# Expert routing by scattered rows: each expert slot in DRAM holds the whole token row and its token number

### Which function is being tuned?

```python
logits = x @ gate_w.T                       # 2048 tokens, 64 experts
w, sel = jax.lax.top_k(softmax(logits), 8)  # each token goes to 8 experts
w = w / jnp.sum(w, axis=-1, keepdims=True)
pos = jnp.sum(jnp.cumsum(oh, axis=0) * oh, axis=-1) - 1
valid = pos < CAP                           # CAP = 64 slots an expert
xin = zeros((E, CAP + 1, H)).at[eid, slot].set(x[tok])
h = silu(einsum('ech,ehi->eci', inp, wg)) * einsum('ech,ehi->eci', inp, wu)
out = einsum('eci,eih->ech', h, wd)
y = zeros((T, H)).at[tok].add(g)            # g: out of the slot, times w
```

### What does the change do?

The normalised row, the 64 weights and the token number (as a float) stand side by side in `XR`, which is the source of the eight indirect scatters; they write 321 floats a slot into `sent`. The table `slots`, the plain store to `routed`, the load of the table and the gathers go. The experts' rows are loaded plainly, from SP's queue. `sent` is first filled with a blank row, 4096 rows of 1,284 bytes. The wait that guards `XR` against being overwritten is now one on the scatters; the last two sequences have places of their own.

```diff
-        XR = sb("XR", [128, 2, XW])
+        XR = sb("XR", [128, 4, XT])
...
-        slots = nc.dram_tensor("slots", (128 * NPE, 1), i32, kind="Internal").ap()
-        routed = nc.dram_tensor("routed", (B * S, XW), fp32, kind="Internal").ap()
+        sent = nc.dram_tensor("sent", (128 * NPE, XT), fp32, kind="Internal").ap()
...
+        def room(b, u):
+
+            return b + 4 - B if isinstance(b, int) and b >= B - 2 else u
...
-            sp.wait_ge(none_ready, 1)
-            sp.dma_start(slots.rearrange("(s n) o -> s (n o)", s=128), none[:, :]).then_inc(cleared, 16)
...
+            slots = sent.rearrange("(s n) w -> s n w", s=128)
+            sp.wait_ge(blank_ready, 1)
+            sp.dma_start(slots, XG[:, 0:1, :].to_broadcast([128, NPE, XT])).then_inc(cleared, 16)
...
-                    sp.wait_ge(row_ready, i * 2 + u + 1)
-                    sp.dma_start(routed[bass.ds((i * 2 + u) * S, S), :], XR[:, u, :]).then_inc(row_stored[u], 16)
...
-            sp.dma_start(GI[:, :], slots.rearrange("(s n) o -> s (n o)", s=128)).then_inc(gi_ready, 16)
+            for r in range(RING):
+                sp.dma_start(XG[:, r, :], slots[:, r:r + 1, :].rearrange("p o w -> p (o w)")).then_inc(gathered[r], 16)
+
+            def rows_in(j, r):
+
+                sp.wait_ge(xg_psum, j + 1 - RING)
+                sp.wait_ge(h_ready, j + 1 - RING)
+                sp.dma_start(XG[:, r, :], slots[:, bass.ds(j, 1), :].rearrange("p o w -> p (o w)")
+                             ).then_inc(gathered[r], 16)
 
             with sp.Fori(0, NPE // RING - 1) as i:
                 for v in range(RING):
+                    rows_in(i * RING + v + RING, v)
                     sp.wait_ge(os_ready, i * RING + v + 1)
...
             def route_normed(b, u):
                 dve.wait_ge(rstd2_ready, b + 1)
 
-                since(dve, row_stored[u], b * 8 - 8 * u)
-                nc.vector.tensor_scalar(XR[:, u, 0:D], X[:, b, :], mv[:, 2, 0:1], rstd[:, 2, :],
+                if not (isinstance(b, int) and b >= B - 2):
+                    since(dve, scattered[u], b * 64 - 64 * u)
+                nc.vector.tensor_scalar(XR[:, room(b, u), 0:D], X[:, b, :], mv[:, 2, 0:1], rstd[:, 2, :],
                                         ALU.subtract, ALU.mult).then_inc(rn_ready, 1)
...
+                nc.vector.tensor_scalar(SI[:, bass.ds(j, 1)] if not isinstance(j, int) else SI[:, j:j + 1],
+                                        XG[:, v, XW:XT], CO[:, C_HALF:C_HALF + 1], None, ALU.add)
...
             def scatter(b, u, half):
 
+                r = room(b, u)
                 if half == 0:
                     pool.wait_ge(idx_ready, b + 1)
 
-                    since(pool, scattered[u], b * 64 - 64 * u)
+                    if not (isinstance(b, int) and b >= B - 2):
+                        since(pool, scattered[u], b * 64 - 64 * u)
                     hold(pool)
-                    nc.gpsimd.tensor_copy(tok[:, u, :], TOK[:, bass.ds(b, 1)])
-                    ch.link(nc.gpsimd.tensor_copy(where[:, u, :], IDX[:, b, :]))
+                    nc.gpsimd.tensor_copy(XR[:, r, XW:XT], TOK[:, bass.ds(b, 1)]).then_inc(tok_ready, 1)
+                    ch.link(nc.gpsimd.tensor_copy(where[:, r, :], IDX[:, b, :]))
+                    pool.wait_ge(tok_ready, b + 1)
+                    hold(pool)
+                    pool.wait_ge(row_ready, b + 1)
                     hold(pool)
                 for k in range(TOPK // 2 * half, TOPK // 2 * (half + 1)):
                     nc.gpsimd.indirect_dma_start(
-                        slots, bass.IndirectOffsetOnAxis(ap=where[:, u, k:k + 1], axis=0), tok[:, u, :], None,
+                        sent, bass.IndirectOffsetOnAxis(ap=where[:, r, k:k + 1], axis=0), XR[:, r, :], None,
                         bounds_check=E * CAP - 1, oob_is_err=False).then_inc(scattered[u], 16)
...
-            pool.wait_ge(gi_ready, 16)
-            pool.wait_ge(row_stored[0], B // 2 * 16)
-            pool.wait_ge(row_stored[1], B // 2 * 16)
-            pool.wait_ge(blank_ready, 1)
-
-            def gather(j):
-
-                if j >= RING:
-                    pool.wait_ge(xg_psum, j + 1 - RING)
-                    pool.wait_ge(h_ready, j + 1 - RING)
-                    hold(pool)
-                nc.gpsimd.indirect_dma_start(
-                    XG[:, j % RING, :], None, routed, bass.IndirectOffsetOnAxis(ap=GI[:, j:j + 1], axis=0),
-                    bounds_check=B * S - 1, oob_is_err=False).then_inc(gathered[j % RING], 16)
```

More of the change, by code:

```diff
@@ L30 @@
 XW = D + E
+XT = XW + 1
 YR = B * S + CAP
@@ L131, in build @@
         TOK = sb("TOK", [128, B], i32)
[L132 to L135, removed]
+        where = sb("where", [128, 4, 8], i32)
         SI = sb("SI", [128, NPE], i32)
-        XG = sb("XG", [128, RING, XW])
+        XG = sb("XG", [128, RING, XT])
         XGT = sb("XGT", [128, 2, 2, 128])
@@ L221, in build @@
         logit_read = sem("logit_read"); scattered = [sem("scattered0"), sem("scattered1")]
-        none_ready = sem("none_ready"); cleared = sem("cleared")
+        cleared = sem("cleared")
         top_ready = sem("top_ready"); ex_ready = sem("ex_ready"); sel_ready = sem("sel_ready")
         place_psum = sem("place_psum"); place_read = sem("place_read")
-        row_ready = sem("row_ready"); row_stored = [sem("row_stored0"), sem("row_stored1")]
-        gi_ready = sem("gi_ready"); gathered = [sem(f"gathered{r}") for r in range(RING)]
+        row_ready = sem("row_ready"); tok_ready = sem("tok_ready")
+        gathered = [sem(f"gathered{r}") for r in range(RING)]
         xg_psum = sem("xg_psum"); xg_ready = sem("xg_ready"); gu_psum = sem("gu_psum")
@@ L230, in build @@
         added = [sem("added0"), sem("added1")]; zero_ready = sem("zero_ready"); blank_ready = sem("blank_ready")
-        sum_begun = sem("sum_begun"); si_ready = sem("si_ready"); idx_ready = sem("idx_ready")
+        sum_begun = sem("sum_begun"); idx_ready = sem("idx_ready")
         parts_ready = sem("parts_ready"); kz_ready = sem("kz_ready"); select_ready = sem("select_ready")
@@ L494, in route_rows @@
                 for c in range(2):
-                    last = nc.tensor.transpose(bank[7][:, c * 128:c * 128 + 128], XR[:, u, c * 128:c * 128 + 128],
+                    last = nc.tensor.transpose(bank[7][:, c * 128:c * 128 + 128], XR[:, room(b, u), c * 128:c * 128 + 128],
                                                identf)
@@ L814, in _ @@
             nc.vector.memset(W2F[:, (FT - 1) * D:FT * D], 0.0).then_inc(w2_cleared, 1)
-            nc.vector.tensor_copy(none[:, :], CO[:, C_NONE:C_NONE + 1].to_broadcast([128, NPE])).then_inc(none_ready, 1)
-            nc.vector.memset(XG[:, :, :], 0.0).then_inc(blank_ready, 1)
+            link(nc.vector.memset(XG[:, 0, :], 0.0))
+            nc.vector.tensor_copy(XG[:, 0, XW:XT], CO[:, C_NONE:C_NONE + 1]).then_inc(blank_ready, 1)
             nc.vector.memset(ones[:, :], 1.0)
@@ L928, in weigh @@
                 link(nc.vector.reciprocal(lsum[:, u, :], lsum[:, u, :]))
-                nc.vector.tensor_scalar(XR[:, u, D:XW], ex[:, u, :], lsum[:, u, :], None,
+                nc.vector.tensor_scalar(XR[:, room(b, u), D:XW], ex[:, u, :], lsum[:, u, :], None,
                                         ALU.mult).then_inc(row_ready, 1)
@@ L1036, in expert_body @@
                 slots_out(i, v)
-            dve.wait_ge(gi_ready, 16)
-            nc.vector.tensor_tensor(SI[:, :], GI[:, :], CO[:, C_HALF:C_HALF + 1].to_broadcast([128, NPE]),
-                                    ALU.add).then_inc(si_ready, 1)
             dve.wait_ge(att_psum, B)
@@ L1623, in add @@
                     bounds_check=2 * YR - 1, oob_is_err=True, compute_op=ALU.add).then_inc(added[j % 2], 16)
-            for j in range(RING):
-                gather(j)
-            pool.wait_ge(si_ready, 1)
             pool.wait_ge(sum_begun, (2 + B) * 16)
             for j in range(NPE):
-                if j + RING < NPE:
-                    gather(j + RING)
                 add(j)
```

### What did one profiled run look like?

How to read it: one execution, slowest core, us unless ns; L and a number is a source line. 1 busy time by engine, 2 the same in 40 slices (tenths; PEclk the granted TensorE clock), 3 DMA queues, 4 the chain that set the end, 5 groups by cost and what they waited for, 6 DMA issues and landing times.

```text
span 809.3 us, 14480 instructions
## 1 busy us (share of the span) xinstructions
PE 647.5 (80%) x3986; PEld 425.6 (53%) x3986; DVE 490.7 (61%) x1402; ACT 431.6 (53%) x1284; POOL 335.7 (41%) x430
## 2 busy tenths in 40 slices
PE   4988899999999997820577576189999999987786
PEld 3867678878887785420233233135444444434554
DVE  5236557887788877440333333366777776658995
ACT  1444465456645664100233332248888888866786
POOL 6011013776777656556577776521221220001210
PEclk9999899999999999665678987559999999999998
DMA  9589000000000000010599997520101100000000
GB/s 303 173 259 360 9 8 16 16 15 29 15 15 15 23 22 16 15 39 1 145 237 245 248 242 155 142 79 27 53 28 52 52 0 0 1 1 14 26 32 33
DMA packets 48630, 63.98 MB, mean 79 GB/s; under 512 B 10257, under 2 KB 38225, under 8 KB 48465
## 3 DMA queue, kind: packets, MB, share of 16 engines
q1 hardware_dynamic: 38352, 54.02, 20.6%
q0 software_dynamic: 10240, 9.52, 7.0%
HBM read 45.86 MB, written 17.65 MB: 78 GB/s over the span
## 4 chain that ended last, share of the span: by engine, by line
PE 48%; issue 17%; ACT 11%; DMA 10%; DVE 7%; POOL 6%; DVEq 0%; POOLq 0%; ACTq 0%; SPq 0%
PE PS L439 8%; PE PS L450 6%; PE PS L487 5%; DMA XG<-routed,GI 5%; PE PS L673 4%; PE PS L475 4%; DMA summed<-OS,SI 4%; PE PS L668 4%; PE PS L652 3%; PE PS L465 3%; POOL slots L1558 2%; ACT WGU L1420 2%; ACT FA L1449 2%; PE PS L696 1%; PE PS L572 1%
## 5 line engine op out<-in xcount | busy, mean ns | idle before, releaser
L1558 POOL DMA_INDIRECT slots<-tok,where x128 | 128.8, 1006 | 48.0 <-issue 34.2
L1540 POOL TENSOR_TENSOR rstd<-veps,negroot 128x1 f32<-128x1 f32 x48 | 29.4, 612 | 238.5 <-DVE veps L1105 128.1
L1063 DVE TENSOR_REDUCE nm<-PS 128x8 f32<-128x1024 f32 x64 | 78.3, 1224 | 40.5 <-PE PS L652 40.4
L1438 ACT ACTIVATE P<-PS 128x512 f32<-128x512 f32 x128 | 75.0, 599 | 34.4 <-PE PS L673 33.1
L1323 ACT ACTIVATE P<-PS,nmx 128x128 f32<-128x128 f32 x256 | 90.1, 383 | 5.4 <-DVE nmx L895 5.0
L439 PE MATMUL PS<-xnT,NV 128*128 128x128 f32 x512 | 66.2, 292 | 7.4 <-ACT BD L1308 7.4
L439 PEld LDWEIGHTS PS<-xnT,NV 128*128 128x128 f32 x512 | 65.5, 208 | 9.2 <-ACT xnT L1304 8.6
L561 PE MATMUL PS<-CO,XG 128*128 128x128 f32 x64 | 17.0, 357 | 60.4 <-DMA XG<-routed,GI 60.4
L1621 POOL DMA_INDIRECT summed<-OS,SI x32 | 51.0, 1592 | 24.3 <-DVE OS L1030 9.4
L450 PE MATMUL PS<-BD,MID 128*128 128x256 f32 x256 | 60.2, 379 | 0.0
L487 PE MATMUL PS<-NV,MID 128*128 128x256 f32 x256 | 59.0, 384 | 0.0
(11 more groups left out here) (195 smaller groups left out, 1421.6 us busy)
## 6 DMA issues: line engine op xcount, KB each, us to landing
WGU<-wgu SPq DMA_DIRECT2D x32, 384.0 KB, 4.2
NV<-summed SPq DMA_DIRECT2D x32, 256.0 KB, 3.0
WD<-wd SPq DMA_DIRECT2D x32, 192.0 KB, 5.0
FA<-fold_a SPq DMA_DIRECT2D x8, 576.0 KB, 3.8
summed<-YS SPq DMA_DIRECT2D x1, 4224.0 KB
FB<-fold_b SPq DMA_DIRECT2D x8, 384.0 KB, 3.1
routed<-XR SPq DMA_DIRECT2D x16, 160.0 KB, 1.8
summed<-YS SPq DMA_DIRECT2D x1, 2176.0 KB
```

What stands on the lines that cost most here:

```text
L1063: nc.vector.tensor_reduce(nm[:, g * KV:g * KV + KV], PS[:, g % 2 * 2:g % 2 * 2 + 2, :].rearrange("p a (k t) -> p (a k) t", t=128), AX.X, A ...
L1438: nc.scalar.activation(PE1[:, kv, :], bank[4 + kv % 2], ACT.Exp, scale=SCALE1).then_inc(e_ready, 1)
L1558: nc.gpsimd.indirect_dma_start(slots, bass.IndirectOffsetOnAxis(ap=where[:, u, k:k + 1], axis=0), tok[:, u, :], None, bounds_check=E * CAP ...
```

### How long did it take before?

| | before |
|---|---|
| median of 3 runs | 803.12 us (801.89 to 805.41) |
| profiled execution, its own time | 811.15 us |
| its span | 809.3 us |
| PE, DVE, ACT, POOL busy | 80%, 61%, 53%, 41% |
| 80 to 340 us (first attention): PE, DVE, POOL busy | 240.36, 190.65, 144.25 us of 260 |
| 340 to 400 us: PE busy, granted clock | 19.40 us of 60, 0.60 |
| 404 to 485 us (experts): PE busy, DMA share, clock | 55.58 us of 81, 0.96, 0.84 |

### What was expected?

The prediction took TensorE to bound the first attention, busy for 240.36 of 260 us. It summed 803 + 112 (wait) + 36 (slow clock) - 6 (gains) = 945 us, and predicted 942 us, between 905 and 978.

### Did it help?

The kernel now needs 11.8% more time.

The changed kernel takes 902.07 us (median of 4 runs, 897.43 to 904.75) against 804.26 us before: 1.118 times as long, 95% interval 1.113 to 1.123. The forecast was 942 us, between 905 and 978.

What follows compares the result with a forecast made beforehand.

Steps and rivals of the forecast that it cites:

- That the new wait binds, and in 12 turns: First attention: the router normalisation waits until all eight scatters of the sequence two earlier have landed, in sequences 2 to 13.
- That the normalisation moves by 9.3 us: First attention: the last four scatters land at about 283.2 us, the normalisation stood at 273.87; 9.3 us a turn, 112 us.
- That PE comes out of the wait at half clock, at 3 us a turn: First attention, after the wait: PE is granted 0.50 for 6 us, doing about 3 us less work; 36 us in all.
- The seam between routing and experts, 3.5 us less: Between routing and experts: table load (1.69 us) and a gather's issue go, first rows come plainly; about 3.5 us less.
- The experts, 3 us less: In the experts: DMA engines, 0.96 busy before, carry the same bytes; 3 us gained for the shorter POOL queue.
- The sum: Whole kernel: 803 + 112 + 36 - 6 = 945 us, though the prediction named 942 us.

### Why the prediction named the right wait and came out 40 us too high

The forecast was 942 us, between 905 and 978; the kernel took 902.07. Two terms of its sum were too large, and these are the steps that failed: the length of the wait (9.3 us a turn forecast, 7.4 measured) and the slow restart of PE behind it (3 us a turn forecast, 1.55 measured). A third, the gain in the experts, was too small. The terms as the forecast rounded them add up to 945 us; for the 942 it named it gave no reason.

**The main cause** is one wait. The changed kernel keeps a sequence's normalised row in place until its scatters have landed, in a place that the sequence two later overwrites. Half of those scatters are issued in the very turn of that overwriting, behind the statistics in POOL's queue, so DVE waits about 7.4 us in each of 12 turns (6.5 to 8.1), 88.3 us in all, and PE with it. Shown by two runs: the wait alone, in the kernel before with its 4-byte scatters, made 908.66 us of it; the change with four places in the loop instead of two, so that the normalisation waits for no scatter, took 797.53 us.

**That the new wait binds, and in 12 turns** (the prediction's first step): right. The trace shows exactly 12 waits for the scatters.

**That the normalisation moves by 9.3 us, because the last four scatters can't start earlier than before and land in 2.94 us**: this step failed in size; it waits 7.4 us. Two parts were mis-sized. The last scatters were taken to start where they stood before, 2.6 us after the start of the last statistics instruction (273.78 to 276.40 us); they start 1.5 us after it (273.44 to 274.93 us), as POOL's two key copies take 0.41 us in place of 1.43 while DVE stands still. In the run without the wait they take 1.43 us again, so they go with DVE's activity. And the landing was taken from a gather of 128 whole rows, 2.94 us, where the last scatter lands in 2.14 us. Together 1.9 us a turn, 23 us in all. Gather and scatter don't carry the same here: of the 16,384 choices of tokens only 4,096 find a slot at their expert, the scatters skip the rest, and the last scatter of most sequences has hardly a row to write. Four scatters of the second sequence, which write all their rows, landed in 2.6 to 2.9 us.

The Trainium skill, GPSIMD Engine Reference, Specifications, says that GpSimd shares its SBUF interfaces with VectorE, with contention from VectorE instructions in a 2-port performance mode or with two SBUF inputs. The trace agrees: the first of the two copies took 1.10 us beside the weighing of the probabilities, which has two such inputs, and 0.24 us with DVE idle. No run here varied that instruction by itself.

**That PE comes out of the wait at half clock, at 3 us a turn**: the mechanism was right, the size wrong. The granted clock was 0.63 in the 4.6 us after the wait and 1.00 in the same place before. With PE kept busy by 29 matmuls a turn that feed nothing and DVE waiting as long as ever, the clock there was 1.00, eight score matmuls took 1.89 us in place of 3.33, and the kernel 885.42 us: 1.55 us a turn in the trace, 16.7 us in the medians, where 36 us were forecast. The forecast read its price from a stretch of 6 us wholly at 0.50 and took half of it as lost in every turn. In the changed kernel a part of the low clock falls into the wait, where it costs nothing: of two turns in a row, one has 3.8 us of it left after the wait and the other 6.0. By the Trainium skill, TensorE: Matmul & The Clock Gate, What's actually happening, the gate passes half of the pulses by default and activity releases it. That is the order of events in this trace: PE is idle from 274.6 us, the granted clock is 0.50 from 278.0 us, and it is 1.00 again from 284.8 us, after PE has resumed at 281.5 us.

**The seam between routing and experts, 3.5 us less**: right; 3.1 us in the traces.

**The experts, 3 us less**: too small, by how much is open. The two traces differ by 7.6 us (116.9 to 109.3). But the kernel before with only the wait added, whose expert code is unchanged, had 113.9 us, and three variants of the changed kernel, with the same plain loads, had 108.1, 109.4 and 109.5, so the gain lies between 4 and 9 us. Who waited for whom in the kernel before and in the changed one (us in total, times, longest; L561 and L570 transpose the rows):

```profile
PE PS L561 <- DMA XG<-routed,GI: 60.4, 22, 29.8
```

```profile
PE PS L570 <- DMA XG<-sent: 28.9, 4, 27.0
PE PS L581 <- DMA WD<-wd: 19.2, 21, 2.5
```

The longest wait in the first two lines is the seam. With the gathers, PE waited another 30.6 us for rows inside the experts; with plain loads it is 1.9 us, and what ends its waits now is mostly weights, 19.2 us in 21 waits. POOL, which no longer issues 32 gathers between its adds, was busy for 48.3 us of this stretch in place of 80.2. That the shorter queue on POOL is the cause, rather than the plain form of the load, is argued from these rows; no run separated the two.

**The sum**: 804.3 + 88.3 + 17.2 (the rest of the turns' growth) - 1.2 - 3.1 - 7.6 = 898 us, against 902.07 measured. The last 4 us have no place in the change that I could name. The sum adds differences of single traces to a median, and executions vary by as much: the traced one of the kernel before took 811.15 us against a median of 804.26, and in the four traces with whole-row scatters, whose code up to there is the same, the first router normalisation began between 106.3 and 112.7 us.

### What carries over to other kernels?

When a buffer gets a new reader that finishes late, count from the write of the next owner back to the last issue of that reader, and look where that issue stands in its engine's order: here it stood behind the very engine that had to wait, and two more places turned a loss of 12% into a gain of 0.7% (797.53 us against 802.99 before, in a run that also has two engines' loops written out). The price of such a wait is the idle time plus the slow restart of PE behind it (1.55 us each here). Here the wait also shortened what a neighbour did beside the waiting engine (POOL's copies, 1.43 to 0.41 us), so a duration read from a busy stretch was too long for the wait. And a transfer through a list of places costs by the rows that it really moves: ask how many of its rows are skipped before taking another transfer's landing for it.

### What did the runs show of the hardware?

- An indirect scatter of 128 rows cost POOL the same whatever it carried: 996 ns with rows of 1,284 bytes, 1,006 ns with 4. Its landing followed the rows that it wrote. Four scatters of the second sequence with all of their 128 rows landed 2.6 to 2.9 us after their start, and the 16 of the last two sequences, which have no slots left to write, after 2.1 us. The Trainium skill, DMA: Bandwidth & Descriptors, Anatomy of one DMA, has about 2.0 us of fixed cost plus the bytes at 436 GB/s. An estimate by it is 2.4 us for the 164 KB of a full scatter and 2.0 us for an empty one; both measured times are longer, and they decide.
- After about 7 us of idle time TensorE's mean clock was 0.63 over 4.6 us; with 0.4 us of idle time in place of the 7 it was 1.00 over a stretch as long. The low clock began while PE was idle, and 3.8 us of it were left after one wait and 6.0 us after the wait before it.
